# A two-layer attention and FFN block: the second attention's scores made in both orientations, with heads stacked to 50 rows

## The edit

The scores are made twice. Once with queries on partitions, for the maxima alone; and once with keys on partitions, so that the exponentials come out already turned, in f32, and need no turning by TensorE and no split. A product is made for one head at a time: transfers copy the head's 16 rows of the high, the low and again the high half one below the other into `kst` and `qst` (48 rows), so that one f16 product holds all three terms. Two more rows hold the constant 1024 on the side of the keys and the negated maxima over 1024, as f16 high and low halves, on the side of the queries, so that the second product already has the maximum subtracted. Those two rows are turned by TensorE, copied by ScalarE, and sent by a transfer that ScalarE issues. The values, kept in f32 (the first attention no longer splits them), are the stationary operand, 32 columns for each head, four heads side by side; the output comes out turned, and TensorE turns it back. There are six buffers each of `kst` and `qst`; the parity masks, the copies of the values and the idle products between the products with the values are gone. The keys are loaded in the order of rows that the stacking wants, laid out on the host.

```diff
         k1s = take([2, DC, P])
-        qh = [take([DC, P], f16) for _ in range(2)]
-        ql = [take([DC, P], f16) for _ in range(2)]
-        kh, kl = take([2, DC, 2, P], f16), take([2, DC, 2, P], f16)
         khl = [take([2, DC, P], f16) for _ in range(2)]
-        vch, vcl = take([2, NH, DH + 1], f16), take([2, NH, DH + 1], f16)
-        pr1 = take([2, 4 * P])
-        pTh, pTl = take([2, 4 * P], f16), take([2, 4 * P], f16)
+        qhl = [take([2, DC, P], f16) for _ in range(2)]
+        kst = [take([NH, P], f16) for _ in range(STACKS)]
+        qst = [take([NH, P], f16) for _ in range(STACKS)]
+        nmh = [take([2, NH], f16) for _ in range(2)]
+        mT = [take([P], f16) for _ in range(2)]
+        pT = take([2, GROUP * P])
+        oT = take([2, GROUP * P])
         o1 = take([2, NH, DH])
-        nm1 = sb("nm1", [P, 4, 4])
+        one_rows = take([P], f16)
+        nm1 = take([2, NH])
...
+            def stack(rows, part):
+                return rows[part * DH:(part + 1) * DH, :, :]
+
+            def keys_stacked(k):
+                at_least(sp, c_st, (k.t + 1 - STACKS) * GROUP)
+                sp.wait_ge(c_kh, k.t + 1)
+                for part in (0, 2):
+                    sp.dma_start(stack(kst[k.t % STACKS], part), khl[k.p][:, 0, :, :]).then_inc(c_kst[k.p], 16)
+                sp.wait_ge(c_kl, k.t + 1)
+                sp.dma_start(stack(kst[k.t % STACKS], 1), khl[k.p][:, 1, :, :]).then_inc(c_kst[k.p], 16)
+
+            def queries_stacked(k):
+                at_least(sp, c_st, (k.t + 1 - STACKS) * GROUP)
+                sp.wait_ge(c_qc, k.t + 1)
+                for part in (0, 1):
+                    sp.dma_start(stack(qst[k.t % STACKS], part), qhl[k.p][:, 0, :, :]).then_inc(c_qst[k.p], 16)
+                sp.wait_ge(c_ql, k.t + 1)
+                sp.dma_start(stack(qst[k.t % STACKS], 2), qhl[k.p][:, 1, :, :]).then_inc(c_qst[k.p], 16)
...
+            steps(sp, T, [(6, keys_stacked), (8, later_loads), (5, queries_stacked)], peel=T)
...
-                pool.wait_ge(c_kl, k.t + 1)
-                for n, to in enumerate((kh, kl)):
-                    for par in range(2):
-                        ins = nc.gpsimd.tensor_tensor(
-                            to[:, k.p, :, par, :], khl[k.p][:, n, :, :],
-                            parity[:, par:par + 1].unsqueeze(2).to_broadcast([P, DC, P]), ALU.mult)
-                ins.then_inc(c_k, 1)
-
-
-            def values(k):
-                if isinstance(k.t, int) and k.t < 2:
-                    pool.wait_ge(m_w3, NT)
-                else:
-                    pool.wait_ge(c_v, (k.t - 1) * 4)
-                nc.gpsimd.tensor_copy(vch[:, k.p, :, :], v1h[:, k.t, :, :])
-                nc.gpsimd.tensor_copy(vcl[:, k.p, :, :], v1l[:, k.t, :, :]).then_inc(c_vv, 1)
...
 
             def c_project(k):
                 pe.wait_ge(c_trc, k.t + 1)
-                mm(bank(1 - k.p)[:, 0:D], bdqs[:, :], xT[:, 0, 0:D], start=True,
...
+                mm(bank(0)[:, 0:D], bdqs[:, :], xT[:, 0, 0:D], start=True, stop=True).then_inc(c_q, 1)
+
+            def c_scores(g):
                 def step(k):
-                    if pair == 0:
...
+                    if g == 0:
+                        pe.wait_ge(c_qst[k.p], qst_from[k.p] + (k.half + 1) * 48)
+                        pe.wait_ge(c_kst[k.p], kst_from[k.p] + (k.half + 1) * 48)
+                    at_least(pe, c_sm, k.t * GROUP + g - 1)
+                    for j in range(GROUP):
+                        n = g * GROUP + j
+                        last = mm(bank(4 + g % 2)[:, j * P:(j + 1) * P], qst[k.t % STACKS][0:3 * DH, n, :],
+                                  kst[k.t % STACKS][0:3 * DH, n, :], start=True, stop=True)
+                    last.then_inc(c_s, 1)
                 return step
 
-            def c_ptrans(s):
+            def c_maxima_turned(k):
+                pe.wait_ge(c_m, k.t + 1)
+                at_least(pe, c_mc, k.t)
+                nc.tensor.transpose(bank(1).bitcast(f16)[0:2 * NH, 0:P],
+                                    nmh[k.p].rearrange("p n h -> p (n h)"), ident_h[:, :]).then_inc(c_mt, 1)
+
+            def c_scores_turned(g):
                 def step(k):
-                    pe.wait_ge(c_e, k.t * 4 + (s + 1))
...
+                    if g == 0:
+                        pe.wait_ge(c_mst[k.p], mst_from[k.p] + (k.half + 1) * 16)
+                    at_least(pe, c_e, k.t * GROUP + g - 1)
+                    for j in range(GROUP):
+                        n = g * GROUP + j
+                        last = mm(bank(6 + g % 2)[:, j * P:(j + 1) * P], kst[k.t % STACKS][0:3 * DH + 2, n, :],
+                                  qst[k.t % STACKS][0:3 * DH + 2, n, :], start=True, stop=True)
+                    last.then_inc(c_st, 1)
                 return step
 
-            def c_values(s):
+            def c_values(g):
                 def step(k):
-                    if s > 0:
...
+                    if g == 0:
+                        at_least(pe, c_f2, k.t - 1)
+                    pe.wait_ge(c_e, k.t * GROUP + g + 1)
+                    for j in range(GROUP):
+                        h = j % 2 * NBD + 2 * g + j // 2
+                        at = (k.t * NH + h) * VW
+                        last = mm(bank(2 + k.p)[j * HW:(j + 1) * HW, g * P:(g + 1) * P], v1_flat[:, at:at + HW],
+                                  pT[:, g % 2, j * P:(j + 1) * P], start=True, stop=True)
                     last.then_inc(c_v, 1)
                 return step
 
+            def c_turned_back(k):
+                pe.wait_ge(c_oc, k.t + 1)
+                for g in range(GROUP):
+                    last = nc.tensor.transpose(bank(2 + k.p)[:, g * P:(g + 1) * P],
+                                               oT[:, k.p, g * P:(g + 1) * P], ident[:, :])
+                last.then_inc(c_ot, 1)
+
             pe.wait_ge(st_done, 1)
-            stages = []
...
+            steps(pe, T, [(1, c_scores_turned(0)), (3, c_scores(0)), (2, c_maxima_turned), (1, c_scores_turned(1)),
+                          (3, c_scores(1)), (0, c_turned_back), (5, c_transposes), (1, c_values(0)),
+                          (1, c_scores_turned(2)), (3, c_scores(2)), (1, c_values(1)), (5, c_project),
+                          (1, c_scores_turned(3)), (3, c_scores(3)), (1, c_values(2)), (1, c_values(3))], peel=T)
...
             def c_qcopy(k):
                 act.wait_ge(c_q, k.t + 1)
-                act.copy(qh[k.p], bank(1 - k.p)[:, 0:D].rearrange("p (c s) -> p c s", c=DC)).then_inc(c_qc, 1)
-
-            def c_exp(s):
+                if k.half > 0:
+                    act.wait_ge(c_qst[k.p], qst_from[k.p] + k.half * 48)
+                act.copy(qhl[k.p][:, 0, :, :], bank(0)[:, 0:D].rearrange("p (c s) -> p c s", c=DC)
+                         ).then_inc(c_qc, 1)
+
+            def c_exp(g):
                 def step(k):
-                    act.wait_ge(c_sm, k.t * 4 + (s + 1))
...
+                    act.wait_ge(c_st, k.t * GROUP + (g + 1))
+                    at_least(act, c_v, k.t * GROUP + (g - 1))
+                    act.activation(pT[:, g % 2, :], bank(6 + g % 2), ACT.Exp).then_inc(c_e, 1)
                 return step
 
-            def c_ptcopy(s):
...
+            def c_maxima_copy(k):
+                act.wait_ge(c_mt, k.t + 1)
+                if k.half > 0:
+                    act.wait_ge(c_mst[k.p], mst_from[k.p] + k.half * 16)
+                act.copy(mT[k.p][0:2 * NH, :], bank(1).bitcast(f16)[0:2 * NH, 0:P]).then_inc(c_mc, 1)
+                act.wait_ge(c_mc, k.t + 1)
+                act.dma_start(qst[k.t % STACKS][3 * DH:3 * DH + 2, :, :], mT[k.p][0:2 * NH, :]
+                              ).then_inc(c_mst[k.p], 16)
+
+            def c_ocopy(k):
+                act.wait_ge(c_v, k.t * GROUP + GROUP)
+                at_least(act, c_ot, k.t - 1)
+                act.copy(oT[:, k.p, :], bank(2 + k.p)).then_inc(c_oc, 1)
+
+            steps(act, T, [(0, c_ocopy), (1, c_exp(0)), (2, c_maxima_copy), (1, c_exp(1)), (5, c_xcopy),
+                           (1, c_exp(2)), (1, c_exp(3)), (5, c_qcopy)], peel=T)
...
-            def a_v_low(k):
-                dve.wait_ge(a_vc, k.t + 1)
-                tt(v1l[:, k.t, :, 0:DH], bank(4 + k.p)[:, D:2 * D].rearrange("p (h e) -> p h e", e=DH),
-                   v1h[:, k.t, :, 0:DH], ALU.subtract).then_inc(a_vl, 1)
...
-            def c_maxima(s):
+            def c_maxima(g):
                 def step(k):
-                    b4 = bank(4 + s).rearrange("p (h s) -> p h s", h=4)
-                    dve.wait_ge(c_s, k.t * 4 + (s + 1))
-                    at_least(dve, c_e, k.t * 4 + (s - 3))
-                    nc.vector.tensor_reduce(nm1[:, s, :], b4, axis=AX.X, op=ALU.max,
-                                            negate=True).then_inc(c_sm, 1)
+                    dve.wait_ge(c_s, k.t * GROUP + (g + 1))
+                    if g == 0:
+                        at_least(dve, c_m, k.t - 1)
```

(146 more changed lines are left out.)

11 lines of the change are left out of this document (removed).

## The program it belongs to

```python
x = x + attention0(layernorm(x), ctx, ctx)   # one head of 256, causal
x = x + moe(layernorm(x))                    # 8 experts, top 2
x = x + attention1(ctx, layernorm(x), ctx)   # 16 heads of 16
x = x + quantised_ffn(layernorm(x))          # fake-quantised, 704 wide

def attention1(k, q, v, Wk, Wq, Wv):         # the part that is changed
    kh, qh, vh = [a.reshape(b, s, 16, 16) @ W.T for a, W in ((k, Wk), (q, Wq), (v, Wv))]
    scores = einsum('bqhd,bkhd->bhqk', qh, kh) / 4
    return einsum('bhqk,bkhd->bqhd', softmax(scores), vh)
```

## The kernel as it stood

| | |
|---|---|
| time, median of 3 runs | 533.67 us (533.62 to 535.82) |
| the profiled execution's own time | 535.37 us |
| its span in the profile | 533.7 us |
| busy: TensorE (PE), VectorE (DVE), ScalarE (ACT), GpSimd (POOL) | 443.6, 432.7, 309.5, 296.2 us |

### Profiler output for the unedited kernel

How to read it: one execution, slowest core, us unless ns; L and a number is a source line. 1 busy time by engine, 2 the same in 40 slices (tenths; PEclk the granted TensorE clock), 3 DMA queues, 4 the chain that set the end, 5 groups by cost and what they waited for, 6 DMA issues and landing times.

```text
span 533.7 us, 14026 instructions
## 1 busy us (share of the span) xinstructions
PE 443.6 (83%) x5010; PEld 352.1 (66%) x5010; DVE 432.7 (81%) x980; ACT 309.5 (58%) x774; POOL 296.2 (56%) x478
## 2 busy tenths in 40 slices
PE   4988877827999999999999858889888883887693
PEld 3877765513899999999989745777777762332251
DVE  1788886577699899998999545999999987889893
ACT  2666666625344543445536335999999996255660
POOL 6455578612476666776665377588888830000054
PEclk9999998977899999999999975999999995799998
DMA  8555561331121231112422199000000000000012
GB/s 280 202 200 185 193 229 62 104 50 61 32 70 60 65 118 60 60 59 64 120 62 57 59 193 155 12 14 17 20 20 20 10 2 1 0 0 0 2 55 102
DMA packets 31157, 41.05 MB, mean 77 GB/s; under 512 B 5552, under 2 KB 26320, under 8 KB 31120
## 3 DMA queue, kind: packets, MB, share of 16 engines
q1 hardware_dynamic: 23168, 26.83, 15.5%
q0 software_dynamic: 6912, 13.41, 10.3%
q10 hardware_dynamic: 1040, 0.38, 0.3%
HBM read 31.29 MB, written 9.32 MB: 76 GB/s over the span
## 4 chain that ended last, share of the span: by engine, by line
PE 36%; DVE 23%; ACT 14%; issue 12%; DMA 7%; POOL 5%; DVEq 1%; SPq 1%; ACTq 0%; POOLq 0%
PE ps L802 18%; PE ps L813 7%; ACT region_w L1147 5%; DMA region_r<-in_ctxT 3%; ACT region_w L1156 3%; DVE nm L1539 2%; DVE region_w L1643 2%; DVE region_w L1546 2%; PE ps L709 1%; DVE region_w L1321 1%; DVE region_w L1665 1%; PE ps L791 1%; DMA xs<-in_x 1%; ACT region_w L1140 1%; PE ps L678 1%
## 5 line engine op out<-in xcount | busy, mean ns | idle before, releaser
L802 PE MATMUL ps<-region_r,region_x 128*128 128x128 f16 x1872 | 112.5, 221 | 3.6 <-DVE region_x L1453 2.0
L802 PEld LDWEIGHTS ps<-region_r,region_x 128*128 128x128 f16 x1872 | 109.1, 99 | 5.5 <-issue 2.8
L1147 ACT ACTIVATE region_w<-ps,nm 128x128 f32<-128x128 f32 x256 | 77.2, 434 | 6.9 <-DVE nm L1539 6.9
L560 POOL DMA_INDIRECT planes<-region_r,dest_i x39 | 48.6, 1246 | 42.4 <-DVE region_r L1446 42.4
L1085 ACT ACTIVATE region_r<-ps 128x512 f32<-128x512 f32 x39 | 23.3, 598 | 75.7 <-PE ps L802 75.7
L813 PE MATMUL ps<-region_r 128*128 128x256 f16 x468 | 57.5, 273 | 1.9 <-DVE region_r L1440 1.9
L553 POOL DMA_INDIRECT xg_row<-rows_kept,source_i x39 | 39.8, 1020 | 33.6 <-DVE source_i L1412 17.6
L1546 DVE TENSOR_TENSOR region_w<-ps,region_w 128x512 f16<-128x512 f32 x64 | 43.9, 686 | 7.5 <-ACT region_w L1156 5.1
L813 PEld LDWEIGHTS ps<-region_r 128*128 128x128 f16 x468 | 44.1, 98 | 6.5 <-DVE region_r L1459 2.1
L1539 DVE TENSOR_REDUCE nm<-ps 128x4 f32<-128x512 f32 x64 | 43.5, 682 | 4.0 <-PE ps L884 4.0
L1156 ACT CAST region_w<-ps 128x512 f16<-128x512 f32 x64 | 42.6, 665 | 3.3 <-PE ps L894 3.2
(11 more groups left out here) (257 smaller groups left out, 1035.7 us busy)
## 6 DMA issues: line engine op xcount, KB each, us to landing
region_x<-in_experts SPq DMA_DIRECT2D x10, 768.0 KB, 4.4
stage<-in_experts SPq DMA_DIRECT2D x6, 768.0 KB, 4.4
xs<-in_x SPq DMA_DIRECT2D x4, 512.0 KB, 9.0
region_r<-in_ctxT SPq DMA_DIRECT2D x16, 128.0 KB, 4.3
rows_kept<-region_x SPq DMA_DIRECT2D x16, 128.0 KB, 2.3
region_w<-in_ctxT SPq DMA_DIRECT2D x16, 128.0 KB, 2.1
out_x<-region_r SPq DMA_DIRECT2D x16, 128.0 KB, 1.7
xs<-planes POOLq DMA_DIRECT2D x2, 768.0 KB, 10.2
```

The lines of the kernel that those rows point to most:

```text
L560: pool.indirect_dma_start(out=planes[:, :], in_=y_out[:, n % 2, :], in_offset=None, out_offset=bass.IndirectOffsetOnAxis(ap=dest_i[:, n:n ...
L802: last = mm(bank(1 + 2 * k.p + n // HC)[:, n % HC * P:(n % HC + 1) * P], w[:, c, n * P:(n + 1) * P], xgT[:, k.p, (a + c) * P:(a + c + 1) * P],
L1147: last = act.activation(pr1[:, s % 2, j * P:(j + 1) * P], bank(4 + s)[:, j * P:(j + 1) * P], ACT.Exp, bias=nm1[:, s, j:j + 1])
```

## Measured

Change in run time: +6.2%.

The changed kernel takes 567.88 us (median of 4 runs, 566.68 to 568.12), 1.0624 times the kernel before (95% interval 1.0594 to 1.0653): 6.2% slower. The profiled execution took 568.12 us, its span is 566.4 us against 533.7.

What follows compares the result with a forecast made beforehand. VectorE was taken to bound the second attention, ScalarE just behind. From 533.7 us, 15 periods falling from 7.19 to 5.5 us save 25, fill and drain add 2, the first attention gives 1: 509.7, say 509 us, between 499 and 524.

Steps and rivals of the forecast that it cites:

- the step that took the clock of 1.00 for a property of the stage: Second attention, TensorE: work priced at the granted clock of 1.00 read in the old steady state, 4.6 us a tile.
- The other side: Second attention: clock falls to its lower level, TensorE's 4.6 us a tile doubles to 9.2, about 564 us; slower, chance 0.07.
- the reason given for it: Second attention: without the idle products the granted clock falls from 1.00 to its lower level, giving about 564 us.
- the tile at the full clock: Second attention's steady state: three engines near 4.8 us, imperfectly meshed, take 5.5 us a tile, saving 25 us over 15 periods.
- the 16 f32 products with the values: Second attention, TensorE, each tile: 16 f32 products on column strips at 0.05 us each.
- the products of the scores: Second attention, TensorE, each tile: 32 short f16 products at 0.06 us each.
- +2 us: Second attention's fill and drain: two transfers in a tile's chain and the turning back add 2 us.
- the start of the stage: Second attention, ahead of its first normalisation: the forecast's sum has no term for it.
- The subtraction that left it: First attention: one subtraction fewer gives about 1 us.

## Review

### Why the prediction was wrong

**The main cause is TensorE's clock.** The second attention of the changed kernel runs at a granted clock of 0.50 (1.2 GHz) from its first products to its last; a tile takes 8.87 us, where the kernel before took 7.19 us at 1.00. One burst of 24 idle products ahead of tile 3, and nothing else, brings the clock to 1.00 for the tiles behind it and the tile to 5.40 us, and the time from 567.88 to 536.84 us. With idle products in the fill alone (the fill runs from the stage's first normalisation to the first tile's reciprocal, with which its output begins), none in the steady tiles, a tile takes 5.40 us and the kernel 522.95 us (one run). The 15 periods from the first tile's reciprocal to the last one's then take 76.40 us instead of 122.36: at 0.50 they cost 46 us more.

**Wrong: the step that took the clock of 1.00 for a property of the stage.** The forecast gave TensorE 4.6 us a tile, priced by products at the full clock, and read 1.00 in a window of the old stage's steady state as the clock that the new one would have. TensorE then was the bound, with 8.87 us. The other side was named, 564 us with the clock at its lower level, but as a chance of 0.07. That it comes within 4 us of the measured time is partly luck: it put 30 us on the 15 periods and nothing more on the fill, and the periods took 16.5 us more and the fill 15.0.

**Wrong too: the reason given for it.** The lower clock was tied to the idle products that the change drops. The kernel before without its idle products took 534.42 us (one run), at clocks of 0.94 to 1.00 in its steady state; the changed kernel with as many idle columns put back took 585.75 us (one run) at 0.50, and with 16 idle products a tile 601.9 us at 0.50. What decides in these runs is whether something has raised the clock. Both kernels start the stage at 0.50, after TensorE has stood idle ahead of the first turning, for 4.22 us in the kernel before and for 6.86 us in the changed one, which then idles for 6.56 us more until the stacked queries have landed. The old work raises the clock again, as its windows show:

```profile
325.00:330.00 5.00, 4.45 (x33) 2.73 (x33) 2.81 (x5) 3.72 (x14) 4.53 (x9) 0.50 1.14 166
330.00:335.00 5.00, 5.00 (x46) 4.02 (x43) 3.57 (x7) 3.82 (x12) 1.29 (x3) 0.53 0.71 125
335.00:340.00 5.00, 4.48 (x77) 3.64 (x76) 4.28 (x10) 4.22 (x15) 1.80 (x5) 1.00 0.00 0
```

The new work does not: 0.50 in every window from 320 to 480 us, though TensorE is recorded busy for 30.00 of 30 us in those from 370 to 460. But it holds the full clock once something else has raised it, behind the burst up to the last two tiles, where TensorE has gaps again.

The Trainium skill has both sides of this on its page "TensorE: Matmul & The Clock Gate": under "HAM oscillation — how this bites in real kernels", that waits for transfers send TensorE back to the lower clock, which agrees with 0.78 and then 0.50 around the idle stretches here; and under "What's actually happening", that activity releases the throttle. If activity is what the records call busy, this trace disagrees: 30.00 of 30 us at 0.50.

Why the old products raise the clock and the new ones do not was not isolated. The f32 products on column strips, as those with the values are, do not keep it low by themselves: eighty records of that form, idle work that both kernels have just ahead of the stage, ran from 310.44 to 314.46 us in the changed kernel, and the clock was 0.50 from 311 to 314 us and 1.00 from 315 to 317.

**Right in the sum, not in its terms: the tile at the full clock.** The forecast put VectorE and ScalarE at 4.8 us a tile, TensorE at 4.6, and the tile at 5.5 for three engines that do not mesh. At the full clock the tile is 5.40 us, and the 15 periods give back 29.4 us, where 25 was forecast; so the transfers and the waits between engines do not set the tile. But TensorE and VectorE are busy for 29.37 and 29.09 of 30 us, so 5.3 and 5.2 us a tile, and mesh almost without loss, while ScalarE needs 3.5. The 5.5 was met because work priced too low and a loss put too high made up for each other, which is luck. One term of it can be named: the 16 f32 products with the values, priced by records at 0.05 us each, leave 32 records a tile (512 in the stage). And the products of the scores, priced at 0.06 us, are recorded with 0.098 us each (50.4 us for 512) where most of the stage runs at the full clock, and with 0.153 us at 0.50.

**Mis-sized: the fill.** "+2 us" for two transfers in a tile's chain and for the drain was far too small. From the first normalisation to the first reciprocal it is 35.27 us instead of 20.29, so +15.0. The first scores start 9.0 us after the low half of the queries is ready (324.52 to 333.57 us); in the kernel before it was 0.06 us. The last copy of the first queries needs 6.9 us of that from issue to landing, at a time at which the transfers that add the expert rows fill the DMA engines (share 1.18); the median of all 96 copies is 2.6 us, and 2.6 us is also what it takes when most of those transfers are left out. From the first scores to the first reciprocal it is then 22.0 us instead of 16.0, for the longer chain and the lower clock together, which no run separates.

```profile
region_w<-region_w SPq DMA_DIRECT2D x96, 64.0 KB, 2.6
```

With idle products in the fill it is +18.6, of which some 4 us are the first turning's wait for them and up to 10 us their own time between the first scores. So the span there is only 12.5 us shorter than before, and 2.0 us of these are an earlier start of the stage's loads in that one execution (300.06 instead of 302.05 us). What the fill would take at the full clock without them is not shown.

**Put at nothing: the start of the stage.** The first normalisation comes 18.3 us after the loads of keys are issued, instead of 15.8. It waits for the rows that come back from the experts; VectorE stood idle 2.78 us for the last of them, 0.26 us in the kernel before. In every run of the new stage with all the adding transfers this stretch took 17.8 to 18.8 us; with most of them left out it took 16.2. At that time the change sends six small transfers with the constant rows and the first copies of the keys, beside the adding transfers; that they cause it is argued, not tested alone.

**Not shown: the first attention.** The subtraction that left it was put at 1 us. The second stage's loads of keys are issued 0.11 us earlier (301.94 against 302.05 us), but from execution to execution the same code varies more: 299.88 to 302.44 us in six runs with the change, 300.60 and 302.05 us in two without.

### What to carry to other kernels

Read the granted clock where a stage starts, not only in its steady state, and price TensorE at both levels when a change makes it the bound: a column "busy 30.00 of 30" does not say that the clock will rise. Where a change puts a transfer between TensorE and its first operands, try dense work on TensorE until they land, and then look whether the stage holds the clock by itself; one burst was worth 31 us here. And price the fill by the landing times of the stretch in which it lies, beside what else is in the queues there, not by those of the steady state.

### What was not expected of the hardware

The clock has a memory: the same work in the same program runs at 0.50 or at 1.00, at 8.87 or 5.40 us a tile, by what came before it. Sixteen idle products of 128 columns spread over each tile did not raise it (11.09 us a tile at 0.50); 24 of 512 columns in a row did, in 6.34 us, and the tiles behind them kept it.
